# Two-head features as row tiles of 64 rows, with the PSUM banks dealt anew

**Trace summary.** One profiled execution on the slowest core, in us unless ns is written; L12 is line 12 of the kernel. 1 busy time (PEld: TensorE's weight loads), 2 busy tenths in 40 slices (PEclk: granted clock), 3 DMA queues, 4 the chain that ended last, 5 costly groups with the idle time before them and its releaser, 6 DMA issues.

```text
span 2818.0 us, 57806 instructions; the slowest of 8 cores (2811.1 to 2818.0 us)
## 1 busy us (share of the span) xinstructions
PE 2734.6 (97%) x18338; PEld 1526.1 (54%) x18338; DVE 1539.8 (55%) x3103; ACT 1209.9 (43%) x2109; POOL 552.3 (20%) x306
## 2 busy tenths in 40 slices
PE   3999999999999999979999999999999999999999
PEld 2666666667777777634444444444444444444444
DVE  5666666556666666765655455455643333333333
ACT  2777777776777777634444444444300000000000
POOL 1111111003444454441000000000022121112211
PEclk9999999999999999989999999999999999999999
DMA  9755555466677777586462444255855554454443
GB/s 191 201 143 144 145 142 141 100 143 186 208 217 225 217 222 222 173 210 157 120 150 90 113 119 118 85 135 130 197 174 180 180 179 174 170 176 169 167 171 124
DMA packets 349664, 458.64 MB, mean 163 GB/s; under 512 B 210352, under 2 KB 282304, under 8 KB 337088
## 3 DMA queue, kind: packets, MB, share of 16 engines
q1 hardware_dynamic: 327568, 395.41, 47.2%
q0 software_dynamic: 12592, 25.97, 6.0%
q10 hardware_dynamic: 9216, 33.56, 2.9%
HBM read 249.64 MB, written 180.36 MB: 153 GB/s over the span
## 4 chain that ended last, share of the span: by engine, by line
PE 95%; DMA 2%; DVE 1%; issue 1%; ACT 1%; SPq 0%; DVEq 0%; ACTq 0%; POOL 0%; POOLq 0%
PE pc L1379 23%; PE pc L1308 13%; PE pc L1424 12%; PE pc L1434 12%; PE pc L1326 8%; PE pc L1300 7%; PE pf L1225 4%; PE pa L1434 4%; PE pa L1379 4%; PE pf L1181 4%; PE pa L1245 2%; PE pa L1201 2%; DMA arena<-x 1%; ACT arena L542 1%; SPq L324 0%
## 5 line engine op out<-in xcount | busy, mean ns | idle before, releaser
L542 ACT ACTIVATE arena<-pf 128x512 bf16<-128x512 f32 x1024 | 601.3, 596 | 265.8 <-PE pf L1225 153.0
L1379 PE MATMUL pc<-arena 128*128 128x512 bf16 x3072 | 685.3, 380 | 9.5 <-DMA arena<-w,idxh 7.8
L1379 PEld LDWEIGHTS pc<-arena 128*128 128x128 bf16 x3072 | 300.3, 98 | 373.2 <-issue 12.2
L1308 PE MATMUL pc<-arena 128*128 128x256 bf16 x3584 | 464.6, 273 | 35.3 <-DMA arena<-arena 33.2
L1308 PEld LDWEIGHTS pc<-arena 128*128 128x128 bf16 x3584 | 349.8, 98 | 100.6 <-issue 36.8
L1121 DVE SCALAR_TENSOR_TENSOR arena<-pc,arena 128x512 f32<-128x512 f32 x192 | 132.8, 692 | 419.5 <-PE pc L1424 263.9
L1434 PE MATMUL pc<-arena 128*128 128x512 bf16 x1536 | 342.3, 379 | 2.9 <-DMA arena<-w,idxw 2.4
L1424 PE MATMUL pc<-arena 128*128 128x512 bf16 x1536 | 342.2, 379 | 1.9 <-DVE arena L1121 1.9
L1018 DVE SCALAR_TENSOR_TENSOR arena<-pc,arena 128x512 bf16<-128x512 f32 x256 | 176.8, 691 | 287.0 <-ACT arena L635 162.4
L1597 POOL TENSOR_TENSOR arena<-arena,ctxT 128x1024 f32<-128x1024 f32 x64 | 152.3, 2401 | 600.7 <-DMA arena<-x1scr 587.8
L1326 PE MATMUL pc<-arena 128*128 128x512 bf16 x1024 | 265.7, 379 | 0.7 <-DVE arena L859 0.4
(11 more groups left out here) (107 smaller groups left out, 2833.1 us busy)
## 6 DMA issues: line engine op xcount, KB each, us to landing
arena<-x SPq DMA_DIRECT2D x64, 1024.0 KB, 6.2
hscr<-arena SPq DMA_DIRECT2D x128, 512.0 KB, 3.0
arena<-hscr SPq DMA_DIRECT2D x64, 1024.0 KB, 5.5
x1scr<-arena SPq DMA_DIRECT2D x32, 1024.0 KB, 4.4
out<-arena ACTq DMA_DIRECT2D x64, 512.0 KB, 4.3
arena<-x1scr SPq DMA_DIRECT2D x31, 1024.0 KB, 9.4
xqscr<-arena SPq DMA_DIRECT2D x16, 1792.0 KB, 7.1
arena<-xqscr SPq DMA_DIRECT2D x16, 1792.0 KB, 9.8
```

The lines of the kernel that those rows point to most:

```text
L542: act.activation(qk[f % 4][:, h * 512:h * 512 + 512], PF[:, h * 512:h * 512 + 512], AF.Exp).then_inc(s_exp, 1)
L1308: i_m = pe.matmul(bank[:, jj * 256:(jj + 1) * 256], wt[:, dc, c:c + 128], xt[:, dc, :], start=(first and dc == 0 and jj == 0), stop=(dc == ...
L1379: i_m = pe.matmul(bank, wt[:, dc, :], mv[:, dc, :], start=(first and dc == 0), stop=(dc == 3), skip_group_check=True)
```

**Starting point.**

| | before |
|---|---|
| time, median of three runs | 2820.61 us (2817.41 to 2915.49) |
| profiled execution: time, span of its slowest core | 2819.52 us, 2818.0 us |
| busy share of the span: TensorE, VectorE, ScalarE | 97%, 55%, 43% |
| chain of waits: TensorE's share | 95% |
| of it feature matmuls (lines 1181, 1225) | 4% + 4% |

**Task.**

```python
D = 1024; H, DH, F = 16, 64, 256; SEQ = 8192
def attn(x):                       # x = layernorm of the input
    q, k, v = x @ Wq + bq, x @ Wk + bk, x @ Wv + bv          # split into 16 heads of 64
    q_prime, k_prime = exp(q @ wq_feat), exp(k @ wk_feat)    # 64 -> 256 per head
    context = einsum('bnhf,bnhd->bhfd', k_prime, v)
    D_inv = 1 / (einsum('bnhf,bhf->bnh', q_prime, k_prime.sum(1)) + 1e-6)
    out = einsum('bnhf,bhfd,bnh->bnhd', q_prime, context, D_inv)
    return out @ Wproj + bproj
x = x + attn(layernorm(x))
x = x + ffn(layernorm(x))          # one expert of 8, chosen per batch element from the mean of the layernorm
```

**Change tried.** The features of two heads become two matmuls of 64 rows, one on rows 0 to 63 and one on rows 64 to 127, that write two different banks. The features of two steps f are issued together every fourth slot, into four banks instead of two, and one exp covers two banks (1024 elements) instead of one. To free the two banks, K, V and Q projections have one Y bank where they had two (with another order of products and evictions), the output projection one where it had two, and the context and the attention one where they had two. The division runs once per feature step on 4 heads' columns instead of once per two steps on 8. Two applications of the second layernorm that VectorE did go to ScalarE. The feed-forward stage keeps its six banks under other names.

```diff
-    PF = ctx.enter_context(nc.psum_tensor("pf", [128, 1024], F32))
-    PA = ctx.enter_context(nc.psum_tensor("pa", [128, 1024], F32))
-    PC = [ctx.enter_context(nc.psum_tensor(f"pc{i}", [128, 1024], F32)) for i in range(2)]
-    CX = [PC[i][:, 0:512] for i in range(2)]
-    CY = [PC[i][:, 512:1024] for i in range(2)]
-    bX = [PC[0][:, 0:512], PC[0][:, 512:1024]]
-    bY = [PC[1][:, 0:512], PC[1][:, 512:1024]]
-    bZ = [PA[:, 0:512], PA[:, 512:1024]]
+    PF = [ctx.enter_context(nc.psum_tensor(f"pf{i}", [128, 1024], F32)) for i in range(2)]
+    PA = ctx.enter_context(nc.psum_tensor("pa", [128, 512], F32))
+    PX = [ctx.enter_context(nc.psum_tensor(f"px{i}", [128, 512], F32)) for i in range(2)]
+    PY = ctx.enter_context(nc.psum_tensor("py", [128, 512], F32))
+    CX = [PX[i][:, :] for i in range(2)]
+    CY = PY[:, :]
+    bX = [PX[0][:, :], PX[1][:, :]]
+    bY = [PY[:, :], PF[1][:, 512:1024]]
+    bZ = [PA[:, :], PF[1][:, 0:512]]
...
-    PLAN_A = [[(0, 1)], [(1, 1)], [(0, 2)], [(1, 2)], [(0, 6)], [(1, 6)], [(0, 5)], [],
-              [(1, 5)], [(0, 7)], [(1, 7)], [(0, 4)], [(1, 4)], [(0, 3)], [(1, 3)], []]
+    PLAN_A = [[(0, 1)], [(0, 2)], [(1, 1)], [(0, 6)], [(1, 2)], [(1, 6)], [(0, 7)], [],
+              [(0, 5)], [(1, 7)], [(0, 3)], [(0, 4)], [(1, 5)], [(1, 4)], [(1, 3)], []]
+    EVICT_A = [[], [(0, 2)], [], [], [(1, 2)], [], [], [],
+               [(0, 7)], [], [(0, 3)], [(0, 4)], [(1, 7)], [(1, 4)], [(1, 3)], []]
     PLAN_B = [[], [], [(0, 1)], [(0, 2)], [], [], [(0, 6)], [(0, 5)],
               [], [], [(0, 7)], [], [], [], [(0, 4)], [(0, 3)]]
 
     PLAN_P = [(0, 0, 4), (0, 4, 8), None, None, (1, 0, 4), (1, 4, 8), None, None,
-              (2, 0, 4), (2, 4, 6), None, (2, 6, 8), (3, 0, 4), (3, 4, 8), None, None]
+              (2, 0, 4), (2, 4, 8), None, None, (3, 0, 4), (3, 4, 8), None, None]
...
-        def exp(hf):
-            f, h = hf // 2, hf % 2
-            act.wait_ge(s_ft, hf + 1)
-            if hf >= 8:
-                act.wait_ge(s_cx, hf - 7)
-            act.activation(qk[f % 4][:, h * 512:h * 512 + 512], PF[:, h * 512:h * 512 + 512],
-                           AF.Exp).then_inc(s_exp, 1)
+        def exp(f):
+            act.wait_ge(s_ft, 2 * f + 2)
+            if f >= 4:
+                act.wait_ge(s_cx, f - 3)
+            act.activation(qk[f % 4], PF[f % 2][:, :], AF.Exp).then_inc(s_exp, 1)
...
-                if 2 <= T < 2 * NG + 2 + NH:
-                    exp(16 * (T - 2) + k)
+                if 2 <= T < 2 * NG + 2 + NH and k % 4 < 2:
+                    exp(8 * (T - 2) + 2 * (k // 4) + k % 4)
...
-                    if k in (4, 5, 8, 9) and T not in Y_ON_DVE:
-                        if k == 4 and L >= NH + 2:
+                    if k in (6, 7, 10, 11):
-                        apply_y(L, xB[(L - NH) % 4], k - 4 if k < 8 else k - 6)
+                        apply_y(L, xB[(L - NH) % 4], k - 6 if k < 8 else k - 8)
...
             p = P % 8
-            src = PA[:, (P % 2) * 512:(P % 2) * 512 + 260]
+            src = PA[:, 0:260]
             acc = ctxacc[:, p * 260:(p + 1) * 260]
-            dve.wait_ge(s_cx, 4 * P + 4)
+            dve.wait_ge(s_cx, 2 * P + 2)
...
-        def quotient(j):
-            u, jj = j // 4, j % 4
-            att = PA.rearrange("p (b x) -> p b x", x=512)[:, :, 0:260].rearrange(
-                "p b (r f) -> p b r f", f=65)
-            dd = dq[j % 2]
-            dve.wait_ge(s_cx, 2 * FB + 4 * j + 4)
-            c0 = mark(dve.tensor_scalar(dd[:, 0:8].rearrange("p (b r) -> p b r", r=4),
-                                        att[:, :, :, 64], 1e-6, None, ALU.add))
+        def quotient(f):
+            u, p = (f - FB) // 8, f % 8
+            att = PA[:, 0:260].rearrange("p (r f) -> p r f", f=65)
+            dd = dq[f % 2]
+            dve.wait_ge(s_cx, f + 1)
+            c0 = mark(dve.tensor_scalar(dd[:, 0:4], att[:, :, 64], 1e-6, None, ALU.add))
             dve.wait_ge(s_d, c0)
-            c1 = mark(dve.reciprocal(dd[:, 8:16], dd[:, 0:8]))
+            c1 = mark(dve.reciprocal(dd[:, 4:8], dd[:, 0:4]))
             dve.wait_ge(s_d, c1)
-            if jj == 0 and u >= 2:
+            if p == 0 and u >= 2:
                 dve.wait_ge(s_ta[u % 2], 16 * (u // 2))
             dve.tensor_tensor(
-                attk[u % 2][:, jj * 512:(jj + 1) * 512]
-                .rearrange("p (b r k) -> p b r k", b=2, k=64),
-                att[:, :, :, 0:64],
-                dd[:, 8:16].rearrange("p (b r) -> p b r", r=4).to_broadcast([128, 2, 4, 64]),
-                ALU.mult).then_inc(s_qt, 1)
+                attk[u % 2][:, p * 256:(p + 1) * 256].rearrange("p (r k) -> p r k", k=64),
+                att[:, :, 0:64], dd[:, 4:8].to_broadcast([128, 4, 64]), ALU.mult
+            ).then_inc(s_qt, 1)
...
-            dve.scalar_tensor_tensor(dst, (CX if half == 0 else CY)[1], 1.0, dst,
+            dve.scalar_tensor_tensor(dst, CX[1], 1.0, dst,
                                      ALU.mult, ALU.add).then_inc(s_res, 1)
...
-                for b, n in plan(T, 2 * i) + plan(T, 2 * i + 1):
+                for b, n in evictions(T, 2 * i) + evictions(T, 2 * i + 1):
...
-                    f = 8 * (T - 2) + i - 1
-                    if 0 < f < FB:
-                        context_add(f // 2)
-                        if f // 2 >= 8 * (NG - 1):
-                            context_final(f // 2 - 8 * (NG - 1))
-                    elif FB < f < 2 * FB:
-                        quotient((f - FB) // 2)
-                if proj and i in (0, 2, 5, 6):
-                    residual(u_p, {0: 0, 2: 1, 5: 2, 6: 3}[i])
+                    P = 4 * (T - 2) + i // 2 - 1
+                    if 0 <= P < FB // 2:
+                        context_add(P)
+                        if P >= 8 * (NG - 1):
+                            context_final(P - 8 * (NG - 1))
+                if FB <= 8 * (T - 2) + i - 2 < 2 * FB:
+                    quotient(8 * (T - 2) + i - 2)
+                if proj and i in (0, 2, 4, 6):
+                    residual(u_p, {0: 0, 2: 1, 4: 2, 6: 3}[i])
...
-        def feat_k(hf):
-            f, tt = hf // 2, hf % 2
+        def feat_k(f):
             g, p, half = f // 16, (f % 16) // 2, f % 2
-            if hf % 32 == 0:
+            if f % 16 == 0:
                 for b in range(2):
                     pe.wait_ge(s_c11[b], 2 * g + 1)
                     pe.wait_ge(s_c12[b], 2 * g + 1)
                     pe.wait_ge(s_c21[b], 2 * g + 1)
                     pe.wait_ge(s_c22[b], 2 * g + 1)
-            if hf >= 2:
-                pe.wait_ge(s_exp, hf - 1)
-            c = half * 256 + tt * 128
-            pe.matmul(PF[:, tt * 512:tt * 512 + 512], KT[g % 2][:, p, c:c + 128],
-                      wkf[:, :], start=True, stop=True).then_inc(s_ft, 1)
-
-        def context(hf):
-            f, tt = hf // 2, hf % 2
+            for tt in range(2):
+                for par in range(2):
+                    c = half * 256 + tt * 128
+                    r = slice(64 * par, 64 * par + 64)
+                    i_f = pe.matmul(PF[half][:, par * 512 + tt * 256:par * 512 + tt * 256 + 256],
+                                    KT[g % 2][r, p, c:c + 128],
+                                    wkf[r, par * 256:par * 256 + 256], start=True, stop=True,
+                                    skip_group_check=True)
+                    if tt == 1:
+                        i_f.then_inc(s_ft, 1)
+
+        def context(f):
             g, p, half = f // 16, (f % 16) // 2, f % 2
             P = f // 2
-            if hf % 32 == 0:
+            if f % 16 == 0:
                 for b in range(2):
                     pe.wait_ge(s_c11[b], 2 * g + 2)
                     pe.wait_ge(s_c12[b], 2 * g + 2)
                     pe.wait_ge(s_c21[b], 2 * g + 2)
                     pe.wait_ge(s_c22[b], 2 * g + 2)
-            if half == 0 and tt == 0 and P >= 2:
-                pe.wait_ge(s_cev, P - 1)
-            pe.wait_ge(s_exp, hf + 1)
+            if half == 0 and P >= 1:
+                pe.wait_ge(s_cev, P)
+            pe.wait_ge(s_exp, f + 1)
             for par in range(2):
-                for c in range(2):
-                    o = (P % 2) * 512 + (par * 2 + c) * 65
-                    w = tt * 512 + par * 256 + c * 128
-                    i_c = pe.matmul(PA[:, o:o + 65], qk[f % 4][:, w:w + 128],
-                                    V[g % 2][:, 2 * half + tt, 2 * p + par, :],
-                                    start=(half + tt + par + c == 0),
-                                    stop=(half == 1 and tt == 1),
-                                    skip_group_check=True)
+                for tt in range(2):
+                    for c in range(2):
+                        o = (par * 2 + c) * 65
+                        w = par * 512 + tt * 256 + c * 128
+                        i_c = pe.matmul(PA[:, o:o + 65], qk[f % 4][:, w:w + 128],
+                                        V[g % 2][:, 2 * half + tt, 2 * p + par, :],
```

(162 more changed lines are left out.)

**Outcome.** Slower: a run takes 1.5% more time than it did.

| | before | after |
|---|---|---|
| ratio of the times, 95% interval | 1 | 1.0152 [1.0118, 1.0186] |
| median of the runs | 2821.45 us | 2982.38 us (2856.63 to 3250.57) |
| profiled span, slowest core | 2818.0 us | 2855.1 us |
| first to last K feature matmul | 556.4 us | 527.8 us |
| first to last Q feature matmul | 592.2 us | 644.6 us |

The change makes the kernel 1.5% slower, about 43 us.

The account below looks back on a forecast made before the run. The prediction took TensorE to bound both stages that the change touches. It summed 2820 - 30 (K and V stage) + 35 (Q stage) = 2825, and a little for the rest: 2832 us, range 2765 to 2895 us.

Parts of the forecast that it names:

- Row tiles run together: K and Q features: if two row tiles stream together, 1024 passes halve, 113 us less TensorE work, 56 us in each stage.
- A change of mode, between 128 and 64 rows, costs about 0.1 us: TensorE: 512 changes between full and half rows at 0.1 us, 51 us in all, 26 in each stage.
- The K and V stage gains 30 us: K and V stage: keeps about 30 us of gain, since evictions from its one Y bank fit behind other work.
- VectorE rises to 17.3 us a step with its inner waits, as much as TensorE will need: Q stage: more divisions add 2.5 us a step to VectorE; with waits it reaches 17.3 us, TensorE needs 17.9.
- The one bank makes the engines wait in turn, 20.1 us a step, 35 us over 28 steps: Q stage: TensorE waits about 1.1 us per division chain, with 0.87 us other work; 18.85 us a step becomes 20.1.
- A little for the rest: Whole kernel: a small unspecified addition that takes the sum from 2825 to 2832 us.
- The other side, 2735 us: Both stages keep 45 us if mode changes are nearly free and VectorE keeps up; chance 0.17 of over 2% faster.

**Why the prediction was right on the time, and which of its steps failed.**

The forecast was 2832 us, within 2%, and the changed kernel is 1.5% slower, inside the range. That it would be slower, but by under 2%, came true; the size did not. A loss of 12 us was forecast and one of about 43 measured (37.1 between the two profiled spans), and the wide range took up the difference. The main cause of the outcome is the hand-over of the one attention bank in the Q stage. TensorE waits there for a division that stands late in VectorE's queue: by the starts, attentions are 103.8 us late in all for divisions, where it was 11.4 us before. That lengthens the Q stage from 592.2 to 644.6 us and takes more than the row tiles give. With full rows put back in the changed kernel the stage took 654.6 us, so the rest of the change costs it 62.4 us and the row tiles give back 10.0. No run gave the changed kernel its second attention bank back. That bank and queue are the cause rests on these late starts and on two runs told below: one took the bank away from the kernel before, the other moved the division in the changed kernel's queue.

- **Row tiles run together: right.** Eight 64-row matmuls of 256 columns take 0.54 us with the change back to full rows, where eight full-row ones took 0.87. In the trace after, the second matmul of a pair starts 3 to 4 ns behind the first. This agrees with the Trainium skill, "TensorE: Matmul & The Clock Gate", Part 3, which has tiles in different row groups start about 4 ns apart.
- **A change of mode, between 128 and 64 rows, costs about 0.1 us: right.** In the K and V stage of the trace after, TensorE starts the features 0.10 us late, and the work behind them 0.10 us late (0.54 us for what four pairs at 0.109 us would do in 0.44). This fits the Trainium skill, "TensorEngine Tiling (Array Packing)", Key Properties: "Mode switching requires drain". With full rows put back in the changed kernel the K stage took 29.7 us more.
- **The K and V stage gains 30 us: right.** It gained 28.6, in spite of its one Y bank: with full rows put back it took 557.5 us, against 556.4 before.
- **VectorE rises to 17.3 us a step with its inner waits, as much as TensorE will need: this step failed.** The count of divisions was right, but a division of 256 elements took 425 ns where 478 was put in, and VectorE worked 14.6 us of a step of 20.6, or 16.4 with its inner waits of 1.8. And the amount of work cost nothing: the kernel before, changed only to divide eight times a step with its two attention banks kept, took 0.997 [0.9956, 0.9984] of its time, at 18.6 us a step.
- **The one bank makes the engines wait in turn, 20.1 us a step, 35 us over 28 steps: the mechanism was right, the size too small.** The step became 20.6 us, (20.6 - 18.85) x 28 = 50 us, and the stage grew by 52.4. The forecast priced the wait by the division's own chain, where only 0.87 us of other work lies between two attentions; the trace shows 0.46 us there, and 1.69 us where the division stands behind a residual sum, statistics and evictions, which the forecast left out. Moving the division ahead of the statistics and evictions, with the same work, took the Q stage to 601.0 us and the kernel to 0.9983 [0.9972, 0.9994] of before. Taking the second attention bank away from the kernel before, with the division already per step, cost 89.8 us of the Q stage.
- **"A little for the rest", 7 us: too small.** With no Q projection left to fill the gaps, the stretch behind the last Q feature grew by 12.7 us. Of these 5.0 lie before the last attention, where TensorE still waits up to 1.33 us at a time for a division, and 7.8 behind it, where the output projection's one bank puts its pieces 2.90 us apart, of which 1.01 us is wait for the residual sum. With two banks for the last four steps the pieces were 1.73 us apart; that gave 7.1 us back there and 4.2 us of the whole stretch.
- **The other side, 2735 us** (2820 - 2 x 45 is 2730), needed a mode change that is nearly free and a VectorE that keeps up with the hand-over. Neither held: the changes cost 0.10 us each, and VectorE does not keep up in this order of its queue, though it has the time.

Row tiles alone, in the old banks and one feature step at a time, gave 1.0052 [1.0032, 1.0072]: two changes of mode per feature step eat nearly the whole saving, and more waits for the exp of 1024 elements make it a small loss. Grouping two steps makes the rows pay, and the grouping as built here takes two banks, of which the attention's costs more than the rows give.

**What to carry to other kernels.**

A bank that one engine fills and another empties is a hand-over. With one bank, what counts against the filler's other work is the whole stretch of the reader's queue up to the end of the reading instruction, not that instruction's own time, so walk that queue slot by slot and put the reader first: here that took 43.6 us off the Q stage. Row tiles pay by the length of a run between two changes of mode (here 0.20 us for both, against 0.11 us saved per pair of 256 columns). Before PSUM banks are taken for them, ask which of the other banks still has work beside it to hide its wait, also in the last steps, where nothing else runs.

**What the hardware showed that was not expected.**

- Doubling the divisions made the kernel before faster, 0.997 [0.9956, 0.9984], which I read so: each division frees its own bank, and the extra instructions of 0.154 and 0.178 us were cheaper than a wait for both banks. The starts bear it out: before, 38 pairs of attentions start 0.25 us after the end of the division that they wait for, 11.4 us late in all, and with one division per feature step it is 3 attentions and 1.7 us, while the Q stage fell by 14.8 us. Undoing the wait alone was not tried.
- Two exps of 512 elements took 2 x 0.596 us and one of 1024 elements 1.02 us; ScalarE's busy time fell by 68 us, and nothing of it reached the time, since ScalarE hardly ends a wait of TensorE.
- Waits below about 0.16 us do not show as idle time of TensorE, whose records are that much longer than its pace: the 0.10 us of a change of mode is seen only in the starts, and a wait for a division is longer than its idle time shows (86.5 us of idle time in the Q stage after, for 103.8 us of late starts for a division).
